# Row scores of the windowed attention, four heads per unit in both banks

## The edit

In the windowed attention a unit M now holds four consecutive heads, not two. TensorE writes the mask into bank 0 and bank 1, then the four heads' products, even heads in bank 0 and odd ones in bank 1, taking turns, and signals once. VectorE makes two reductions, one per bank, and signals once. A unit waits for the release of the unit before it, not of the one before that (RING is 1), and the turned maxima go to bank 0 always. There are 4 units per query tile in place of 8; the list deals them out by the same weights. The second attention is left as it was.

```diff
@@ -207,7 +207,7 @@
     NJ = 8 if windowed else 4
     rounds = 4 if windowed else 8
     per_group = rounds // 4
-    units = 8 if windowed else 16
+    units = 4 if windowed else 16
     weight = {"Z": 0, "S": 4 if windowed else 2, "O": 5, "O1": 5, "H": 2, "T": 2, "J1": 4, "J": 4, "V1": 4, "V": 4}
     project = [(k, n, 1) for n in range(2) for k in ("V1", "V")] + [("T", 0, 2), ("T", 1, 2)] \
         + [(k, j, 2) for j in range(NJ) for k in ("J1", "J")]
@@ -257,7 +257,8 @@
     nc = pr.nc
     pr.prefix = name
     NPJ = 2 * KD
-    UPT = 8 if windowed else 16
+    UPT = 4 if windowed else 16
+    RING = 1 if windowed else 2
     MU = TPS * UPT + TPS
     RND = 4 if windowed else 8
     RPG = RND // 4
@@ -562,10 +563,11 @@
                         k = n + max(i - 1, 0) + (1 if i and n % UPT > UPT // 2 else 0)
                         dve.wait_ge(scores_done, b * MU + k + 1)
                         if windowed:
-                            h = n % UPT // 2 * 4 + n % 2
                             lo = WINDOW if i == 0 else 0
-                            scores = psum[:, k % 2, :].rearrange("p (h c) -> p h c", h=2)[:, :, lo:]
-                            ins = dve.tensor_reduce(row_max[:, i, h:h + 3:2], scores, AX.X, ALU.max)
+                            h = n % UPT * 4
+                            for odd in range(2):
+                                scores = psum[:, odd, :].rearrange("p (h c) -> p h c", h=2)[:, :, lo:]
+                                ins = dve.tensor_reduce(row_max[:, i, h + odd:h + odd + 3:2], scores, AX.X, ALU.max)
                         else:
                             h = n % UPT
                             ins = dve.tensor_reduce(row_max[:, i, h:h + 1], psum[:, k % 2, :], AX.X, ALU.max)
@@ -584,7 +586,7 @@
                         k = (n + 1) * UPT + n + (UPT // 2 + 1 if n < TPS - 1 else 0)
                         dve.wait_ge(scores_done, b * MU + k + 1)
                         dve.tensor_copy(maxT[:, n * P:(n + 1) * P],
-                                        psum[0:2 * NH, k % 2, 0:P]).then_inc(max_done, 1)
+                                        psum[0:2 * NH, k % RING, 0:P]).then_inc(max_done, 1)
                     elif kind == "H":
 
                         dve.wait_ge(x_done, x + 1)
@@ -666,18 +668,21 @@
                         if n in (0, UPT // 2):
 
                             pe.wait_ge(stack_in[s][2 * n // UPT], (it + c // 2) * LOADS + LOADS)
-                        if k >= 2 or not first(it, c):
-                            pe.wait_ge(max_done, b * MU + k - 1)
+                        if k >= RING or not first(it, c):
+                            pe.wait_ge(max_done, b * MU + k + 1 - RING)
                         bank = psum[:, k % 2, :]
                         if windowed:
-                            pe.matmul(bank, cst["ident_bf"][:], window_bf[:, 0, :], start=True, stop=False)
+                            banks = [psum[:, odd, :] for odd in range(2)]
+                            for bank in banks:
+                                pe.matmul(bank, cst["ident_bf"][:], window_bf[:, 0, :], start=True, stop=False)
                             for m in range(2):
-                                h = n % UPT // 2 * 4 + n % 2 + 2 * m
                                 lo = 0 if i else WINDOW
-                                ins = pe.matmul(bank[:, 2 * m * P + lo:2 * (m + 1) * P],
-                                                stacked(q_stack, s, h, SROWS, slice(i * P, (i + 1) * P)),
-                                                stacked(k_stack, s, h, SROWS, slice((i - 1) * P + lo, (i + 1) * P)),
-                                                start=False, stop=(m == 1))
+                                for odd, bank in enumerate(banks):
+                                    h = n % UPT * 4 + odd + 2 * m
+                                    ins = pe.matmul(bank[:, 2 * m * P + lo:2 * (m + 1) * P],
+                                                    stacked(q_stack, s, h, SROWS, slice(i * P, (i + 1) * P)),
+                                                    stacked(k_stack, s, h, SROWS, slice((i - 1) * P + lo, (i + 1) * P)),
+                                                    start=False, stop=(m == 1))
                         else:
                             h = n % UPT
                             ins = pe.matmul(bank, stacked(q_stack, s, h, SROWS, slice(i * P, (i + 1) * P)),
@@ -685,10 +690,10 @@
                         ins.then_inc(scores_done, 1)
                     elif kind == "N":
                         k = (n + 1) * UPT + n + (UPT // 2 + 1 if n < TPS - 1 else 0)
-                        pe.wait_ge(max_done, b * MU + k - 1)
+                        pe.wait_ge(max_done, b * MU + k + 1 - RING)
                         pe.wait_ge(neg_ready, b * TPS + n + 1)
                         pe.sem_inc(passed, 1)
-                        pe.transpose(psum[0:2 * NH, k % 2, 0:P],
+                        pe.transpose(psum[0:2 * NH, k % RING, 0:P],
                                      neg_parts[:, n].rearrange("p c h -> p (c h)").bitcast(F32),
                                      cst["ident"][:]).then_inc(scores_done, 1)
                     elif kind == "S":
```

## The computation

```python
def attention(x, wq, wk, wv, wo):            # the first attention, on x of 8 x 512 x 256
    q = (x @ wq).reshape(b, s, 16, 16)       # 16 heads of 16
    ...
    mask = (j <= i) & (i - j <= 128)
    scores = jnp.einsum('bqhd,bkhd->bhqk', q, k) * scale
    scores = jnp.where(mask[None, None], scores, jnp.finfo(scores.dtype).min)
    probs = jax.nn.softmax(scores, axis=-1)
    out = jnp.einsum('bhqk,bkhd->bqhd', probs, v).reshape(b, s, -1)
    return out @ wo
...
    x = x + _L0_attn_a_ref(_layernorm(x, axis=-1), ...)   # windowed attention, then a gated FFN
    x = x + _L0_ffn_ref(_layernorm(x, axis=-1), ...)      # 2 of 8 experts of 1024
    x = x + _L0_attn_b_ref(_layernorm(x, axis=-1), ...)   # full attention
    x = x + _L0_ffn_ref(_layernorm(x, axis=-1), ...)
```

## Where the time went without the edit

| | before |
|---|---|
| median of 3 runs | 2863.53 us (2839.98 to 2898.04) |
| profiled execution, its span | 2854.65 us, 2852.9 us |
| PE busy, instructions | 2320.9 us (81%), 11872 |
| DVE busy, instructions | 1528.1 us (54%), 3206 |
| ACT busy | 937.9 us (33%) |
| POOL busy | 665.0 us (23%) |
| L568, row maxima of the first attention | 157.6 us busy, 256 times |
| idle of VectorE before L568 | 236.9 us |

### Its profile

How to read it: one execution, slowest core, us unless ns; L and a number is a source line. 1 busy time by engine, 2 the same in 40 slices (tenths; PEclk the granted TensorE clock), 3 DMA queues, 4 the chain that set the end, 5 groups by cost and what they waited for, 6 DMA issues and landing times. The chain is left out here.

```text
span 2852.9 us, 35859 instructions
## 1 busy us (share of the span) xinstructions
PE 2320.9 (81%) x11872; PEld 1478.0 (52%) x11872; DVE 1528.1 (54%) x3206; ACT 937.9 (33%) x1256; POOL 665.0 (23%) x602
## 2 busy tenths in 40 slices
PE   0788999989878884799995478888889933599997
PEld 0234444445557673688884133333333333488886
DVE  7444555545355554455553567777676434455553
ACT  0012222223421110355552014454444711355543
POOL 2011000110024332344552200000000026354543
PEclk9879999999988997899997659999997965799999
DMA  4534442243032101234324533332332051243422
GB/s 133 96 60 69 76 73 53 50 61 66 2 135 45 45 27 28 79 74 104 69 27 92 103 50 75 76 69 57 75 67 31 2 150 30 58 104 69 104 30 27
DMA packets 132644, 188.31 MB, mean 66 GB/s; under 512 B 36846, under 2 KB 82318, under 8 KB 128272
## 3 DMA queue, kind: packets, MB, share of 16 engines
q1 hardware_dynamic: 101776, 156.45, 24.2%
q0 software_dynamic: 30720, 29.99, 7.1%
HBM read 120.50 MB, written 69.60 MB: 67 GB/s over the span
## 5 line engine op out<-in xcount | busy, mean ns | idle before, releaser
L571 DVE TENSOR_REDUCE b_row_max<-banks 128x1 f32<-128x512 f32 x512 | 334.6, 687 | 123.9 <-PE banks L683 110.5
L492 ACT ACTIVATE b_probs<-banks 128x1024 f32<-128x1024 f32 x256 | 254.4, 1025 | 297.3 <-PE banks L719 296.0
L568 DVE TENSOR_REDUCE a_row_max<-banks 128x2 f32<-128x512 f32 (+1 forms) x256 | 157.6, 623 | 236.9 <-PE banks L677 232.7
L492 ACT ACTIVATE a_probs<-banks 128x1024 f32<-128x1024 f32 x128 | 130.1, 1024 | 360.7 <-PE banks L712 360.6
L683 PE MATMUL banks<-b_k_stack,b_q_stack 48*128 48x512 f32 x512 | 224.7, 543 | 26.8 <-DVE b_row_max L571 26.5
L683 PEld LDWEIGHTS banks<-b_k_stack,b_q_stack 48*128 48x128 f32 x512 | 86.7, 201 | 248.7 <-DVE b_row_max L571 220.8
L1299 PE MATMUL banks<-n_rowsT,n_fc_parts 128*128 128x512 f32 x768 | 182.8, 394 | 2.1 <-DVE n_rowsT L1199 2.1
L1299 PE MATMUL banks<-m_rowsT,m_fc_parts 128*128 128x512 f32 x768 | 182.3, 393 | 2.1 <-DVE m_rowsT L1199 2.1
L646 PE MATMUL banks<-a_zT,a_wqk 128*128 128x512 f32 x256 | 152.9, 692 | 31.7 <-DVE a_rows L537 20.3
L1314 PE MATMUL banks<-n_hid_parts,n_fc_parts 128*128 128x512 f32 x768 | 178.3, 391 | 0.0
L1314 PE MATMUL banks<-m_hid_parts,m_fc_parts 128*128 128x512 f32 x768 | 178.2, 391 | 0.0
(11 more groups left out here) (234 smaller groups left out, 4003.0 us busy)
## 6 DMA issues: line engine op xcount, KB each, us to landing
qk_parts<-a_parts SPq DMA_DIRECT2D x32, 512.0 KB, 2.8
m_fc<-in_fc SPq DMA_DIRECT2D x16, 1024.0 KB, 7.6
qk_parts<-b_parts SPq DMA_DIRECT2D x32, 512.0 KB, 2.8
n_fc<-in_fc SPq DMA_DIRECT2D x16, 1024.0 KB, 7.2
a_q_stack<-qk_parts SPq DMA_DIRECT2D x96, 128.0 KB, 5.6
a_k_stack<-qk_parts SPq DMA_DIRECT2D x96, 128.0 KB, 8.5
b_q_stack<-qk_parts SPq DMA_DIRECT2D x96, 128.0 KB, 4.4
b_k_stack<-qk_parts SPq DMA_DIRECT2D x96, 128.0 KB, 7.0
```

Source lines behind the costliest of these rows:

```text
L492: act.activation(probs[:, r % 2, s, :], psum[:, 2 + 2 * (n % 2):4 + 2 * (n % 2), :].rearrange("p a c -> p (a c)"), ACT.Exp, scale=SCALE).t ...
L568: ins = dve.tensor_reduce(row_max[:, i, h:h + 3:2], scores, AX.X, ALU.max)
L571: ins = dve.tensor_reduce(row_max[:, i, h:h + 1], psum[:, k % 2, :], AX.X, ALU.max)
```

## Expected

The prediction took TensorE to bound the first attention: some 70 us saved by overlapping products, some 30 us back through stalls and a longer chain, so -40 us and 2823 us, 80% between 2790 and 2856.

## On the chip

Change in run time: -0.65%.

The changed kernel took 2828.71 us (median of 20 runs, 2819.31 to 2842.50), the kernel before 2844.90 us in its 20 runs (2833.08 to 2898.04): a ratio of 0.9935, 95% interval 0.9912 to 0.9957. The ratio is formed from the fast runs alone, without one slow run of the kernel before (2898.04 us). So the change makes it faster by 0.65%, some 18 us by the ratio and 16 by the medians. The three runs known ahead had put the kernel before at 2863.53 us, 19 us too high.

A forecast was written before the change was run, and what follows sets the result against it.

The forecast's parts named there:

- What bounds the first attention: Middle of the first attention: TensorE sets the pace, busy 74.1 of 80 us, while VectorE had 41.1 us of work.
- the form of the new unit: First attention's score units: products overlap in pairs, saving 0.59 us each, about 0.5 in the first tile, some 70 us.
- That something comes back: First attention: projection stalls behind VectorE's reductions and a longer chain to transposed scores return 4 us per sequence, some 30 total.
- Where the rest comes back in the middle: Projections between score units: four more stalls per sequence (unhidden one 0.78 us), three longer by 0.5 us, 0.7 us more chain.
- The way to slower: Single ring couples TensorE and VectorE: each of 128 units waits 1.38 us, +177 - 70, or 2970 us.

## Afterwards

### Why the direction was right and the size was not

Terms for what follows: the length of the attention runs from its first q/k projection behind the second turning to its last instruction, in one profiled execution (677.4 us before, 661.1 after). The prologue is the part of the attention ahead of the first transposed scores, and the stacks are q and k of a sequence, laid out for the scores and loaded from memory in 24 transfers of 128 KB. The last maxima of a sequence are put into its q stack by a small transfer, and its transposed scores wait for that.

**What bounds the first attention, and what the change saves there: right in kind, too large in size.** The prediction took TensorE to set the pace and gave 70 us to the form of the new unit. The measured worth is 60 us: with the same units of four heads, but the four products in an order that keeps them from overlapping, the kernel took 2889.88 us, 1.5% more than the kernel before, and the attention 720.9 us against 661.1 with the change. This is the main cause of the gain. Products whose rows lie in different halves of the partitions, into different banks, run at the same time: four of 48 rows by 256 columns hold TensorE for 0.44 us, about as long as two from the same half did before (0.43). No run separates the halves from the banks. A unit of four heads takes 0.97 us and not 1.50, so it saves 0.53 us; the prediction had taken 0.91 us from the transposed scores and so 0.59. By these rows, with 0.46 us in the first query tile, 128 units save some 66 us. The trace agrees with the Trainium skill, "TensorE: Matmul & The Clock Gate", in "Part 3: Packing small matmuls — row/col tiling", by which small products at different positions of the array run concurrently. One reading beside it was wrong: a sequence was put at about 75 us, which is TensorE's busy time in it; it took 82.6 us.

**That something comes back: right; 30 us was too small, and a whole part of the attention was not in the sum.** It came to between 43 and 50 us: units of four heads without the overlap make the attention 43.5 us longer than before, and of the 66 us of the rows 16 are left. So the change nets some 16 to 18 us where 40 were forecast. That the predicted 2823 us lies near the measured 2828.71 is luck in good part: the three runs it started from put the kernel before 19 us higher than its 20 runs do, and from 2844.90 the same sum gives 2805.

The missing term is the prologue: it saved nothing and took 9.4 us more in the trace. There the list puts a fixed number of score units behind each projection of the second sequence, and units twice as large delay those projections and the loads of their stacks. The loads then hold the DMA engines when the small transfer of the maxima is issued: it landed after 11.0 us (median) and not 2.0, and TensorE waited 14.9 us and not 5.0. The trace agrees with the Trainium skill, "DMA: Bandwidth & Descriptors", in "Issuing engines are not separate DMA queues": transfers started by GpSimd and by SyncE interleave on the same 16 engines. With one score unit in place of two between the projections of the prologue the wait was 5.0 us again and the kernel took 2817.11 us (ratio 0.9883 against 0.9935, so about 0.5%). The kernel before, with only the spacing doubled, had the long wait too, 13.6 us. The prediction looked at one sequence in the middle and multiplied by eight. The last row scores were no middle either: from the seventh sequence's first transposed scores to the eighth's it took 63.8 us before and 63.9 after, with no q/k projection between the score units and 4.5 us of waits for reductions.

**Where the rest comes back in the middle: wrong.** The prediction charged it to projections that wait for VectorE behind its longer piece of two reductions, 4 us per sequence. Per sequence it is about 5 us: the row scores take TensorE about 8 us less and the sequence 3.4 us less. But the waits of projections for VectorE did not grow (1.8 us in a sequence before, 1.7 after). With every reduction cut to 0.22 us (and one score unit between projections in the prologue) the sequences still took 78.5 us or more; the kernel before gained nothing from short reductions either (ratio 1.0013). What TensorE's timeline of one sequence shows instead has two parts:

- Up to the issue of the stack loads, 54.8 us before and 51.1 after. The row scores take 6 us less; waits grow from 3.2 to 5.9 us, mainly by turnarounds that a score unit had covered: 1.0 us more at ScalarE's copies behind the turnings of the normalised rows, 0.7 us at the unit behind the turned maxima, which now shares the single ring, and 0.7 us at units that wait for both banks.
- From there to the next sequence's transposed scores, 27.9 us before and 28.3 after, though the row scores take some 2 us less. Here the saving gains nothing. The block of stack loads pins the stretch: with half of its first part left out, the stretch fell to about 26 us in the changed kernel, and to about 25 us where the reductions were short too. In the changed kernel alone the sequence hardly gained by it, 79.2 to 78.8 us, since the clock fell early in each sequence and its first part grew from 51.1 us (52.7 in one of five) to 52.8 us. With loads and reductions cut, and one score unit between projections in the prologue, a sequence took 75 to 77 us.

The clock, by windows of the kernel after around the output product that begins at 419.65 us:

```profile
406.00:409.00 3.00, 2.95 (x21) 1.52 (x22) 1.97 (x4) 1.36 (x2) 0.00 (x0) 1.00 1.10 130
409.00:412.00 3.00, 2.28 (x61) 1.70 (x60) 1.29 (x2) 1.29 (x2) 0.00 (x0) 1.00 1.10 130
412.00:415.00 3.00, 2.21 (x48) 1.66 (x41) 0.96 (x3) 0.60 (x1) 0.00 (x0) 1.00 1.08 135
415.00:418.00 3.00, 1.71 (x12) 0.94 (x11) 2.38 (x7) 0.60 (x1) 0.00 (x0) 1.00 1.10 139
418.00:421.00 3.00, 2.06 (x8) 1.67 (x9) 0.39 (x2) 0.60 (x1) 1.57 (x3) 0.67 1.09 135
421.00:424.00 3.00, 3.00 (x8) 2.33 (x7) 0.40 (x1) 0.00 (x0) 0.53 (x2) 0.50 1.11 135
```

TensorE was busy for 2.28, 2.21 and 1.71 of 3 us, and then the granted clock fell to 0.50, which is 1.2 GHz of 2.4; the output product took 6.75 us, against 3.72 in the same place before, where the clock stayed at 1.00. In these windows TensorE waited 0.7 us for ScalarE's copy of heads, 0.8 at the next turning, and 1.5 us (0.9 before) for the last negated maxima, behind the longer piece of reductions. The same place with short reductions, the output product beginning at 402.84 us:

```profile
397.00:400.00 3.00, 2.21 (x40) 1.51 (x41) 1.19 (x4) 0.60 (x1) 0.00 (x0) 1.00 1.10 139
400.00:403.00 3.00, 1.75 (x14) 1.15 (x13) 1.32 (x7) 1.19 (x2) 0.38 (x1) 1.00 1.09 136
403.00:406.00 3.00, 3.00 (x15) 2.64 (x16) 0.84 (x2) 0.00 (x0) 1.72 (x4) 1.00 1.08 137
```

TensorE was as thinly busy here, but the wait for the maxima was 0.6 us and not 1.5, and the clock stayed at 1.00. In the two kernels of the changed form with short reductions the product took 3.72 us in all eight sequences; in the two with full reductions and the same order of products that were tried beside the change, it was slower in six and in seven of eight. So the longer piece has a share in the end, through the clock and not through the projections. It is not the whole of it: in the kernel before, with short reductions and waits of 0.4 to 0.6 us there, the product was slow in three of eight sequences, as it was with full ones. And where the product was fast, the sequence gained nothing as long as the loads were whole: the wait for the small transfer was then 3.0 to 4.1 us over the first five of them, against 0.7 to 1.9 with full reductions.

**The way to slower.** It had each of the 128 units wait for a full pair of reductions, 177 us. All waits of score units for the reductions came to 19.3 us, 10.9 of them in the prologue, where the units are close together; in a sequence of the middle it was 0.7 us.

What stays open: how what came back divides between the ring of one, the coarser list and the clock outside the prologue, and what makes the clock fall at one place and not at another. The limits overlap, so their shares don't add up. A unit of two heads from opposite halves in one bank wasn't tried; the Trainium skill, "TensorEngine Tiling (Array Packing)", in "Restrictions and Gotchas", says that different row tiles can't access the same PSUM bank at once. No run here shows it.

### What to carry to other kernels

When a unit of interleaved work changes its size, look for every constant that counts units (spacing, lead, ring), the prologue's first, and keep the amount of work it stood for. A saving on the busiest engine is worth what it moves the next limit: follow one period of the trace and ask in each stretch which transfer or turnaround starts the next one, before multiplying. When shortening one suspect moves nothing, cut the period at that suspect and compare the parts: with half of the loads left out the last part had become 1.9 us shorter and the first over 1 us longer, which the whole period (79.2 and 78.8 us) did not show.

### What the runs showed of the hardware

- Four products of 48 rows by 256 columns, taking turns between the two halves of the partitions and between two banks, held TensorE for 0.44 us; two from one half into one bank held it for 0.43. In a kernel of 2845 us that order was worth 60 us.
- Transfers of 16 KB issued by GpSimd landed 2.0 us (median of four) after issue once the loads had drained, and 11.0 us after it among loads of 128 KB that moved about 138 GB/s.
- Shorter reductions saved 13 us of VectorE's time per sequence in either kernel and shortened neither kernel's sequences: 82.3 to 82.4 us, one of 87.8, in the kernel before, and 78.5 to 80.6 in the changed one.
- The output product took 3.72 us at the full clock and 5.1 to 6.8 us where the clock fell, up to 3 us more. It was slow in three of eight sequences before and in six of eight after. One fall came after waits of TensorE no longer than 1.5 us each: 0.7, 0.8, 1.5 and 0.7 us, one after the other with work between.
